# A flag found by a transposition on TensorE and a maximum on VectorE, not by GpSimd's maximum over partitions

**Trace summary.** How to read it: one execution, slowest core, us unless ns; L and a number is a source line. 1 busy time by engine, 2 the same in 40 slices (tenths; PEclk the granted TensorE clock), 3 DMA queues, 4 the chain that set the end, 5 groups by cost and what they waited for, 6 DMA issues and landing times.

```text
span 4149.6 us, 60943 instructions
## 1 busy us (share of the span) xinstructions
PE 2992.4 (72%) x9533; PEld 1978.9 (48%) x9533; DVE 1399.7 (34%) x2788; ACT 508.4 (12%) x942; POOL 2929.5 (71%) x3079
## 2 busy tenths in 40 slices
PE   8997878777767677677666666666666666666669
PEld 3443655555544444444444444444444444444447
DVE  7885323222222222222223333233333333333332
ACT  3442001010000000000011111111111111111110
POOL 0676677777777777777777777777777777777740
PEclk9998999999888888888888887788888877888889
DMA  7899345566444444444443433433334333333326
GB/s 217 291 322 249 123 134 185 188 190 193 151 139 130 139 140 129 140 139 130 136 126 112 116 116 113 116 113 116 116 113 116 116 113 115 115 113 114 114 87 178
DMA packets 280682, 601.63 MB, mean 145 GB/s; under 512 B 91849, under 2 KB 156385, under 8 KB 268002
## 3 DMA queue, kind: packets, MB, share of 16 engines
q0 software_dynamic: 146688, 400.75, 33.4%
q1 hardware_dynamic: 117598, 186.55, 13.3%
q10 hardware_dynamic: 16004, 11.01, 0.9%
HBM read 460.02 MB, written 138.04 MB: 144 GB/s over the span
## 4 chain that ended last, share of the span: by engine, by line
POOL 50%; issue 21%; PE 18%; DMA 6%; DVE 4%; ACTq 1%; POOLq 0%; ACT 0%; DVEq 0%; SPq 0%
POOL messages L674 50%; PE ps_q L1527 8%; PE ps_sum L1613 6%; DMA messages<-table,rows_now 5%; PE ps_q L1812 2%; DVE table_out L1061 1%; DVE h_block L1296 1%; DMA messages<-table,edge_row 1%; ACTq L399 0%; DVE rows_now L1221 0%; DMA table<-table_out 0%; PE ps_q L1658 0%; PE ps_tr L1513 0%; DVE h_block L1302 0%; DVE carry L1304 0%
## 5 line engine op out<-in xcount | busy, mean ns | idle before, releaser
L674 POOL DMA_INDIRECT messages<-table,rows_now x2784 | 2667.1, 958 | 861.8 <-issue 823.9
L1613 PE MATMUL ps_sum<-messages,onehot 128*128 128x256 f32 x5984 | 1833.2, 462 | 1003.2 <-DMA messages<-table,rows_now 958.8
L1613 PEld LDWEIGHTS ps_sum<-messages,onehot 128*128 128x128 f32 x5984 | 1316.9, 229 | 1503.0 <-DMA messages<-table,rows_now 1109.5
L1527 PE MATMUL ps_q<-w_rel,x_t 128*128 128x512 f32 x1568 | 696.5, 597 | 0.6 <-ACT x_t L833 0.6
L1296 DVE TENSOR_TENSOR h_block<-ps_sum,carry 128x256 f32<-128x256 f32 x98 | 41.6, 425 | 1303.6 <-PE ps_sum L1613 1269.1
L1527 PEld LDWEIGHTS ps_q<-w_rel,x_t 128*128 128x128 f32 x1568 | 297.7, 193 | 337.4 <-issue 331.2
L1222 DVE TENSOR_TENSOR onehot<-ps_tr,edge_col 128x2048 f32<-128x2048 f32 x196 | 449.1, 2291 | 0.0
L1061 DVE TENSOR_TENSOR table_out<-ps_q,bias 128x512 f32<-128x512 f32 x392 | 268.2, 690 | 443.4 <-PE ps_q L1527 428.6
L848 ACT ACTIVATE table_out<-table_out 128x512 f32<-128x512 f32 x392 | 238.9, 626 | 752.5 <-DVE table_out L1061 416.1
L1302 DVE TENSOR_TENSOR h_block<-h_block,ps_sum 64x256 f32<-64x256 f32 x98 | 41.6, 424 | 652.9 <-PE ps_sum L1613 652.9
L674 POOL DMA_INDIRECT messages<-table,edge_row x208 | 197.6, 950 | 83.2 <-issue 61.9
(11 more groups left out here) (194 smaller groups left out, 1232.4 us busy)
## 6 DMA issues: line engine op xcount, KB each, us to landing
table<-table_out SPq DMA_DIRECT2D x96, 1024.0 KB, 4.7
carried<-table SPq DMA_DIRECT2D x4480, 1.0 KB
carried<-table ACTq DMA_DIRECT2D x4480, 1.0 KB
messages<-table,rows_now POOLq DMA_INDIRECT x2784
spilled_messages<-messages SPq DMA_DIRECT2D x24, 640.0 KB, 6.1
messages<-spilled_messages SPq DMA_DIRECT2D x120, 128.0 KB, 3.0
w_rel<-slice_weights_t SPq DMA_DIRECT2D x50, 256.0 KB, 3.7
slice_weights_t<-weights_t SPq DMA_DIRECT2D x49, 256.0 KB, 2.6
```

Of the source, the lines that this page charges most:

```text
L674: pool.indirect_dma_start(out=target, out_offset=None, in_=table, in_offset=bass.IndirectOffsetOnAxis(ap=rows, axis=0)).then_inc(semaphore ...
L1527: last = mm(ps_q[c][:, :], x_t[:, slot, k * P:(k + 1) * P], w_rel[:, k, c * bank:(c + 1) * bank], start=(k == 0), stop=(k == 1))
L1613: last = mm(ps_sum[h][:, 0:dim], onehot[:, h, t, :], source, start=(t == 0), stop=(t == tiles[-1]))
```

**Starting point.**

| What | Value |
|---|---|
| time, median of 3 | 4149.65 us (4148.72 to 4153.98) |
| the profiled execution's own time | 4151.78 us |
| span of the profile | 4149.6 us |
| busy: TensorE, GpSimd, VectorE, ScalarE | 72%, 71%, 34%, 12% |
| `furthest` written by VectorE | 278.7 us |
| GpSimd's gathers, 340.38 to 404.62 us | 52, one every 1.26 us |
| a TensorE block of table 1, blocks 45 to 48 | about 7.1 us |
| VectorE's operations on one column | 0.15 to 0.22 us |
| chain that ended last | GpSimd 50%, issue 21%, TensorE 18%, DMA 6%, VectorE 4% |

**Computes.**

```python
x = x + gnn(layernorm(x))          # x: 6250 x 256, float32
x = x + ffn(layernorm(x)[None])[0]

def rgcn_layer(x, W, b):           # twice; W: 8 x 256 x 256
    xt  = einsum('ni,rio->rno', x, W)
    msg = relu(xt[edge_type, src] + b)         # 200,000 edges, dst sorted
    return segment_sum(msg, dst, num_segments=6250)

def ffn(x):                        # 8 heads of 64, 64 slices
    w   = softmax((x @ W_x + b_x) @ W_slice / temperature)
    tok = sum over nodes of w * (x @ W_fx + b_fx), normalised by the sum of w
    return (w @ attention(tok)) @ W_out + b_out
```

**Modification.** GpSimd no longer takes the maximum and compares it. TensorE turns the column `furthest` into a row of the free accumulator `ps_x` between blocks 45 and 46 of table 1, and VectorE takes the maximum of that row and compares it, as one more item of `others`. The item comes last but one: it stands ahead of the third bank's bias of block 45, and `wrap_first_iteration` moves from there to block 46.

```diff
@@ GpSimd, behind gather_free(3, stored)
-            pool.wait_ge(s_furthest, 1)
-            step(pool.tensor_reduce(worst[:, :], furthest[:, 0:1], AX_C, ALU.max))
-            step(pool.tensor_scalar(flag[:, :], worst[:, :], (P - 1) / 2, None, ALU.is_gt))
-            pool.sem_inc(s_flag, 1)
@@ VectorE
+            def set_flag():
+                dve.wait_ge(s_far_turned, 1)
+                step(vec.tensor_reduce(worst[:, :], ps_x[0:1, P:2 * P], AX_X, ALU.max))
+                vec.tensor_scalar(flag[:, :], worst[:, :], (P - 1) / 2, None, ALU.is_gt).then_inc(s_flag, 1)
@@ the list others
-                      wrap_first_iteration)
+                      set_flag, wrap_first_iteration)
@@ TensorE, between the loop over the blocks of table 1 and its last three
+            pe.wait_ge(s_furthest, 1)
+            transpose_into(ps_x[0:1, P:2 * P], furthest[:, 0:1]).then_inc(s_far_turned, 1)
             for n in range(tab_blocks - 3, tab_blocks):
                 table1_block(n, n % 2)
```

More of the change, by code:

```diff
@@ L27 @@
 I32 = mybir.dt.int32
-AX_C = mybir.AxisListType.C
 AX_X = mybir.AxisListType.X
@@ L298, in build_program @@
         s_flag = sem("s_flag")
+        s_far_turned = sem("s_far_turned")
         s_var = sem("s_var")
```

**Predicted.** No bound on the whole kernel was named: GpSimd's 0.51 us was worth nothing behind a spill-store wait, and the table's 1.3 us delay had room. Forecast: no change that matters, 4150.2 us, between 4146 and 4156 us.

**After the run.** New time over old: 0.9952, so close to no change.

The kernel became faster: 4131.92 us (median of 7 runs, 4128.23 to 4145.67) against 4151.89 us (median of 7 runs, 4148.72 to 4154.08) for the kernel before. The ratio is 0.9952, with a 95% interval of 0.9942 to 0.9961. The medians differ by 20.0 us.

What follows compares the result with a forecast made beforehand.

Steps and rivals of the forecast that it cites:

- The step that failed: On GpSimd, removing the maximum and comparison, 0.51 us, gains nothing: the next gather starts at 340.38 us either way.
- The delay at VectorE and TensorE: Around block 45, VectorE waits for TensorE's transposition; the next block turns near 356.7 us, the table ends about 1.3 us later.
- the room ahead of the first gather that needs the whole table: Some 9 us between the table's last store, near 376.3 us, and GpSimd's 37th gather, near 385.7 us.
- What reached the sums: At the first sums: second-weight loads start 1.3 us later, so at most about that much delay reaches the sums.
- The way to the other side: Later second-weight load delays the first gathers' landing by two thirds of 14.78 us, giving 4160 us; slower had chance 0.04.

**Why the prediction was wrong.**

**The cause.** In the kernel before, GpSimd's comparison of one element, run between its gathers, made the 2884 gathers behind it about 7 ns longer, 953 ns at the median and not 946 ns, to the end of the kernel. That is 20.2 us, and the medians of the two kernels differ by 20.0 us (4131.92 against 4151.89 us); so close an agreement is in part luck, as the busy time of the loops' gathers fell by 26.4 us in the two traces. With the comparison alone put back on GpSimd the kernel took 4151.09 us, against 4131.13 us with the maximum over partitions alone put back; the loops' gathers kept GpSimd busy for 2664.6 and 2642.5 us. The change won by taking the comparison off GpSimd; that the maximum over partitions went to TensorE and VectorE did not matter.

**The step that failed.** The prediction said that GpSimd's two operations, 0.51 us together, are followed by a wait of 5.99 us for a spill store, so that taking them away is worth nothing. As to the operations' own time that was right: a wait of 6.07 us for the store stands there in the changed kernel. The next gather started at 339.59 us and not at 340.38 us, but over all traces it starts between 339.4 and 341.9 us with operations at this place and between 339.6 and 340.9 us without. The failure was to price an operation only by its own duration: what it does to later gathers was put at nothing without a reason. The prediction left their pace as it was, at one every 1.26 us, and the change moved just that, to one every 1.25 us. A sign stood in the trace before: gathers of the same shape had a median of 946 ns up to 333 us and 953 ns from 340 us on, with nothing between them but the two operations and a wait.

**The delay at VectorE and TensorE.** It was forecast that VectorE would wait for TensorE's transposition and that the table would end 1.3 us later. The mechanism was right and the size too large. VectorE stood for 1.96 us, its maximum took 0.28 us and its comparison 0.14 us; the next block was turned at 356.37 us, where 356.7 us was forecast, and the table's last two stores were issued 0.92 us later. VectorE took up its maximum at 352.30 us, only 0.09 us after the time at which TensorE's fourth bank had released it before (352.21 us), where 0.22 us had been reckoned for the transposition; from there to the biases it took 0.38 us, where 0.5 us had been reckoned; and the two biases together took 1.27 us, where 1.34 us had been reckoned. One reading was wrong, without consequence: 375.03 us, taken for the landing of the last store, is where SyncE's queue had issued it. In the trace of the kernel before it landed at 378.61 us, so the room ahead of the first gather that needs the whole table, at 385.76 us, was 7 us and not 9 us.

**What reached the sums.** At most about 1.3 us was to reach the first sums; they started at 409.56 us and not at 408.13 us, 1.4 us later. The gather that they waited for was issued earlier and took 17.43 us to land, where the same one took 14.78 us before. The loads of the second weights, which the prediction made answerable for this wait, started at 380.40 us and not at 379.11 us, 1.3 us later as forecast; in all ten traces the first sums start 28.2 to 30.0 us behind them. That the change costs 1.4 us here is not shown, though: in the three traces with the flag made on GpSimd the first sums start at 408.1, 408.1 and 410.0 us, in the seven with it made on VectorE at 409.4 to 411.4 us, and the two groups overlap.

**The way to the other side.** The prediction looked for a larger effect only in the direction of slower, by the second weights' load, which was to lead to 4160 us, and gave faster 3 in 100. No trace shows a delay of that size: the first sums start at 411.4 us at the latest, 3.3 us later than in the kernel before.

**What stays open.** The runs show places where the comparison costs and where not, but not what it leaves in the engine. As GpSimd's last operation ahead of all gathers it cost no step (0.9949 of the time of the kernel before), with no gathers ahead of it but also 111 us of idle time behind it; which of the two matters is open. In the kernel before, one memset of one element behind the comparison doesn't bring 946 ns back (1.0004 of the time), while a memset, an affine select, an iota, a copy with a change of type and a memset do (0.9954); which of these five it takes is open. Only a comparison (`is_gt`) was measured, and no other `tensor_scalar`. Order within one execution is not all of it, either: an iota at GpSimd's start, ahead of all gathers and comparisons (128 x 32 elements), took 0.17 to 0.18 us in the six kernels that hold the comparison anywhere and 0.15 us in the four that don't. The Trainium skill, "GPSIMD Engine Reference", section "Instruction dispatch", says that each GpSimd core runs a small resident program that looks up every instruction's routine and calls it, at tens of cycles an instruction. By the clock of 1.2 GHz that its section "Specifications" states, 7 ns would be an estimate of 8 cycles a gather. A longer look-up would fit such a size; no run here shows it.

**What to carry to other kernels.**

A kernel whose loops are paced by GpSimd's gathers multiplies each nanosecond of a gather by their number, 2884 here behind the flag. So compare the median of one gather in several stretches of the trace before costing an edit to GpSimd's queue: a step such as the 7 ns here points to what ran at that place, and an operation that is free on the timeline can still cost in all that follows it. Here a single-element comparison is better on VectorE; other work of GpSimd behind it, 0.94 us in a wait that was there anyway, gave the same gain.

**What the runs showed of the hardware that had not been expected.**

- The time that GpSimd takes for one gather of the same shape depends on what it ran earlier: 946 ns at the median, and 953 ns behind a comparison that stands between gathers, whether that writes int32 or float32. The later level holds for more than 3600 us, over thousands of gathers.
- A maximum over 128 partitions (0.28 us) or two memsets in the same place leave the gathers at 946 ns.
- Where the comparison stands between gathers, the first gather behind it takes 1.04 to 1.06 us in place of 0.95 us; it takes 0.98 us behind the maximum over partitions alone, 0.96 us behind two memsets, and 0.94 us where nothing stood there.
- The level of a whole execution can differ by 3 ns: two of the ten profiled executions began at 949 ns and the others at 946 ns. Only steps within one execution are compared here.
